# Expert stages over 32 unpadded tiles of sorted token slots, one masked item per (expert, tile), in a hybrid block on one core

## The edit

The slots are no longer padded: 32 tiles of 128 sorted slots (NQ) are gathered once, turned once and kept in `xall`. An item is a pair of an expert and a tile that holds slots of it, at most 32 + 8 - 1 = 39 (NB), and all 39 are always worked on; two registers per item give the expert and the tile. The result of an item is added to `yall` under a mask of the rows that are the expert's, in two VectorE operations (bias, then the matmul's output) in place of one. A tile is scattered when item n + 7 is done, so 32 scatters stand in place of 39; sixteen gathers run ahead in place of eight, and each further gather stands behind a scatter. `yall` is zeroed by GpSimd. On VectorE the list of experts, tiles and masks is made after the slot list (`trow`), not before it; on TensorE the third and fourth chunk of the shared network now stand behind the slot matmuls.

```diff
-        NB, UB = (2 * T + NE * (P - 1)) // P, 8
-        WR = 4
+        NQ = 2 * T // P
+        NB, UB, WR = NQ + NE - 1, 16, 4
...
 (ffn_scalar)
-                if n >= WR:
-                    a.wait_ge(f["b1"], n - WR + 1 + k * RUN["b1"])
-                nc.scalar.activation(xbT[:, n % WR, :], bank[n % 2][:, 0:P], ACT.Copy).then_inc(f["bx"], 1)
+                nc.scalar.activation(xall[:, n * P:(n + 1) * P], bank[n % 2][:, 0:P], ACT.Copy).then_inc(f["bx"], 1)
...
 (ffn_pool)
             def scatter(n):
-                p.wait_ge(f["by"], n + 1 + k * RUN["by"])
+                p.wait_ge(f["by"], 2 * (n + NE) + k * RUN["by"])
...
+            nc.gpsimd.memset(yall, 0.0).then_inc(f["zy"], 1)
...
-            for n in range(NB):
-                if n + UB < NB:
+            for n in range(NQ):
+                scatter(n)
+                if n + UB < NQ:
                     gather(n + UB)
-                scatter(n)
...
 (ffn_vector)
-            nc.vector.tensor_tensor(inb, bcast(blk_b[:], NB), iota_b[:, 1:NB + 1].unsqueeze(1)
-                                    .broadcast_to([P, 2 * NT, NB]), ALU.is_equal).then_inc(f["nx"], 1)
+            nc.vector.tensor_tensor(inb, bcast(blk_b[:], NQ), iota_b[:, 1:NQ + 1].unsqueeze(1)
+                                    .broadcast_to([P, 2 * NT, NQ]), ALU.is_equal).then_inc(f["nx"], 1)
...
+            v.wait_ge(f["ic"], (k + 1) * RUN["ic"])
+            nc.vector.tensor_scalar(trow[:], bank[6][:, 0:NQ], -1.0, 0.0, ALU.add, ALU.max).then_inc(f["tr_i"], 1)
...
+            then(nc.vector.tensor_tensor(part3, past[:].unsqueeze(1).broadcast_to([P, 3, NB, NE]),
+                                         coef[:].unsqueeze(2).broadcast_to([P, 3, NB, NE]), ALU.mult))
+            nc.vector.tensor_reduce(ebf[:], past[:], AX_X, ALU.add).then_inc(f["g"], 1)
+            nc.vector.tensor_reduce(sum3[:], part3, AX_X, ALU.add).then_inc(f["g"], 1)
...
             def result(n):
...
-                v.wait_ge(f["b2"], n + 1 + k * RUN["b2"])
-                nc.vector.tensor_tensor(yrow[:, u, :], bank[4 + n % 2][:, 0:C],
-                                        flat[:, bass.ds(cols_of[n] + (EW - C), C)], ALU.add).then_inc(f["by"], 1)
+                at = v.value_load(tb[0:1, n:n + 1], min_val=0, max_val=NQ * P)
+                tile = yall[:, bass.ds(at, C)]
+                mine = rows_in[:, n:n + 1]
+                if n:
+                    v.wait_ge(f["by"], 2 * n + k * RUN["by"])
+                nc.vector.scalar_tensor_tensor(out=tile, in0=flat[:, bass.ds(cols_of[n] + (EW - C), C)], scalar=mine, in1=tile,
+                                               op0=ALU.mult, op1=ALU.add).then_inc(f["by"], 1)
+                v.wait_ge(f["b2"], n + 1 + k * RUN["b2"])
+                v.wait_ge(f["by"], 2 * n + 1 + k * RUN["by"])
+                nc.vector.scalar_tensor_tensor(out=tile, in0=bank[4 + n % 2][:, 0:C], scalar=mine, in1=tile,
+                                               op0=ALU.mult, op1=ALU.add).then_inc(f["by"], 1)
...
             for n in range(WR - 1):
                 weights(n)
+            (four operations that make rows_in, the masks)
             for c in range(NCH):
+                add_shared(c)
...
 (ffn_tensor)
             shared2(0)
-            shared1(2)
             shared2(1)
...
-            slots(0)
-            slots(1)
-            shared1(3, (0, 1))
-            slots(2)
-            slots(3)
-            shared1(3, (2, 3))
+            for r in range(4):
+                slots(r)
+            shared1(2)
             shared2(2)
+            shared1(3)
             shared2(3)
...
             def layer1(n):
+                at = pe.value_load(tb[0:1, n:n + 1], min_val=0, max_val=NQ * P)
                 pe.wait_ge(f["wc"], n + 1 + k * RUN["wc"])
...
-                                            xbT[:, n % WR, :], start=True, stop=True)
+                                            xall[:, bass.ds(at, P)], start=True, stop=True)
...
             for n in range(NB):
-                if n + 2 < NB:
+                if n + 2 < NQ:
                     turn(n + 2)
                 if n + 1 < NB:
                     layer1(n + 1)
                 layer2(n)
```

More of the change, by code:

```diff
@@ L143, in hybrid_block_kernel @@
         more = w_nat[:, 768:896].rearrange("p (e n) -> p e n", e=NE)
+        cnt = sb("cnt", [P, NE])
+        ends = sb("ends", [P, 2, NE])
+        ends_t = sb("ends_t", [P, 2, NE])
         nblk = sb("nblk", [P, NE])
         endb = sb("endb", [P, NE])
-        begb = sb("begb", [P, NE])
+        coef = sb("coef", [P, 3, NE])
         posn = w_nat[:, 384:512].rearrange("p (n e) -> p n e", n=NT)
@@ L151, in hybrid_block_kernel @@
         past = w_nat[:, 896:896 + NB * NE].rearrange("p (b e) -> p b e", b=NB)
+        part3 = bcr[:].rearrange("p s t -> p (s t)")[:, 0:3 * NB * NE].rearrange("p (w b e) -> p w b e", w=3, b=NB)
+        sum3 = sb("sum3", [P, 3, NB])
         ebf = sb("ebf", [P, NB])
         eb = sb("eb", [P, NB], mybir.dt.int32)
-        spare = sb("spare", [P, NB])
+        tbf = sb("tbf", [P, NB])
+        tb = sb("tb", [P, NB], mybir.dt.int32)
+        rows_in = sb("rows_in", [P, NB])
+        lane_p = sb("lane_p", [P, 1])
         yin = arena[:, 8192:8192 + 2 * NT * C].rearrange("p (q n c) -> p q n c", q=2, n=NT)
-        at = 8192
+        SW = (NQ + 1) * P
+        at = SW
         lane1 = arena[:, at:at + NT * P].bitcast(BF16).rearrange("p (n j) -> p n j", j=P)
         at += NT * P
[L160 to L169, removed]
+        inb = arena[:, at:at + NT * NQ].bitcast(BF16).rearrange("p (n b) -> p n b", b=NQ)
+        at += NT * NQ
+        inb_id = arena[:, at:at + 2 * NT * NQ].bitcast(BF16).rearrange("p (n w b) -> p n w b", w=2, b=NQ)
+        at += 2 * NT * NQ
+        assert at <= 8192
+        xall = arena[:, 0:SW]
+        yall = arena[:, 8192:8192 + SW]
+        at = 8192 + SW
         xrow = arena[:, at:at + UB * C].rearrange("p (s w) -> p s w", s=UB)
         at += UB * C
-        xbT = arena[:, at:at + WR * P].rearrange("p (s w) -> p s w", s=WR)
-        assert at + WR * P <= 8192
+        W1 = FI + NI
+        wst = [arena[:, at + u * W1:at + (u + 1) * W1] for u in range(WR - 1)]
+        wst.append(stage[:].rearrange("p s n c -> p (s n c)")[:, 0:W1])
+        assert at + (WR - 1) * W1 <= 16384
         hbT = conv[:].rearrange("p s h t -> p (s h t)").rearrange("p (s i t) -> p s i t", s=WR, i=NI)
@@ L176, in hybrid_block_kernel @@
                xpad_f[:, 0:NI * CW].rearrange("p (i t) -> p i t", i=NI)]
-        yrow = bcr[:].rearrange("p s t -> p (s t)")[:, 0:UB * C].rearrange("p (s c) -> p s c", s=UB)
-        trow = sb("trow", [P, NB], U32)
-        drow = sb("drow", [P, NB], U32)
+        trow = sb("trow", [P, NQ], U32)
         rows_x = [nc.dram_tensor(f"rows_x{k}", [2 * T, C], F32).ap() for k in range(2)]
@@ L333, in hybrid_block_kernel, with landed, shared_bank @@
         FS = {q: sem(f"f_{q}") for q in (
[L334 to L345, removed]
+            "st", "tr", "xt", "r1", "r1s", "lg", "g", "ge", "ga", "mk", "pf", "nx", "lo", "ic", "tr_i", "eb", "rm", "xw",
+            "l1", "h", "l2", "x", "bt", "bx", "wc", "b1", "bh", "b2", "by", "zy", "so", "dn",
+            *(f"ld{u}" for u in range(UB)), *(f"yl{c}" for c in range(NCH)))}
+        RUN = dict(st=NCH, tr=NCH, xt=NCH, r1=1, r1s=1, lg=1, g=2 * NT + 44, ge=3, ga=3, mk=1, pf=2, nx=4, lo=4, ic=1,
+                   tr_i=1, eb=2, rm=1, xw=32 * NCH, l1=NCH * NI, h=NCH * NI, l2=NCH, x=NCH, yl=16, bt=NQ,
+                   bx=NQ, wc=NB, b1=NB, bh=NB, b2=NB, by=2 * NB, zy=2, so=16 * NQ, dn=2 * NT)
+        def landed(k):
+            return 16 * k * (NQ // UB)
         XB = (0, 1, 6, 7)
+        def shared_bank(c, b):
+            return bank[b][:]
         def ffn_scalar(a, k, ln):
@@ L354, in ffn_scalar, with shared @@
                 nc.scalar.activation(xT[:, cols(c)], bank[XB[c]][:], ACT.Copy).then_inc(f["xt"], 1)
-            for c in range(NCH):
-                if c >= 2:
+            def shared(c, b):
+                if c >= 2 and b == 0:
                     a.wait_ge(f["l2"], c - 1 + k * RUN["l2"])
[L358 to L361, removed]
+                a.wait_ge(f["l1"], c * NI + b + 1 + k * RUN["l1"])
+                nc.scalar.activation(hsT[c % 2][:, b, :], shared_bank(c, b), ACT.Silu,
+                                     bias=b1s[:, b:b + 1]).then_inc(f["h"], 1)
             def x_out(n):
                 a.wait_ge(f["bt"], n + 1 + k * RUN["bt"])
-                if n >= WR:
-                    a.wait_ge(f["b1"], n - WR + 1 + k * RUN["b1"])
-                nc.scalar.activation(xbT[:, n % WR, :], bank[n % 2][:, 0:P], ACT.Copy).then_inc(f["bx"], 1)
+                nc.scalar.activation(xall[:, n * P:(n + 1) * P], bank[n % 2][:, 0:P], ACT.Copy).then_inc(f["bx"], 1)
             def hidden(n):
@@ L376, in hidden @@
                 last.then_inc(f["bh"], 1)
+            for c in range(NCH):
+                for b in range(NI):
+                    shared(c, b)
```

(135 more changed lines are left out.)

## What the kernel has to compute

```python
def _L0_ffn_ref(x, Wr1, br1, Wr2, br2, Ws1, bs1, Ws2, bs2, We1, be1, We2, be2):
    E, K = 8, 2
    xf = x.reshape(-1, Cc)                     # 2048 tokens of 128 numbers
    logits = jax.nn.relu(xf @ Wr1 + br1) @ Wr2 + br2
    gates = jax.nn.softmax(logits, axis=-1)
    tg, ti = jax.lax.top_k(gates, K)
    tg = jax.nn.softmax(tg / K, axis=-1)
    out = jax.nn.silu(xf @ Ws1 + bs1) @ Ws2 + bs2          # the shared network, 128 -> 512 -> 128
    for e in range(E):
        h = jax.nn.silu(xf @ We1[e] + be1[e]) @ We2[e] + be2[e]
        w = jnp.sum(tg * (ti == e), axis=-1)
        out = out + w[:, None] * h
    return out.reshape(Bb, Tt, Cc)
```

## Baseline

| | |
|---|---|
| median of three runs | 839.68 us |
| profiled execution, its own time | 848.29 us |
| its span | 846.4 us |
| TensorE (PE) busy | 675.5 us (80%) |
| VectorE (DVE) busy | 547.5 us (65%) |
| GpSimd (POOL) busy | 400.7 us (47%) |
| gathers (L400), all 78 | 78.0 us, 1000 ns each |
| scatters (L407), all 78 | 79.6 us, 1021 ns each |
| first expert layer: slot list written (L520) | 357.91 us into the span |
| its first transpose of gathered rows on PE (L661) | 370.84 us |
| its first result of a block on DVE (L538) | 375.33 us |
| its first and last scatter start (L407) | 376.44 and 466.28 us |

### Its profile

One profiled execution on the slowest core, in us unless ns is written; L12 is line 12 of the kernel. 1 busy time (PEld: TensorE's weight loads), 2 busy tenths in 40 slices (PEclk: granted clock), 3 DMA queues, 4 the chain that ended last, 5 costly groups with the idle time before them and its releaser, 6 DMA issues.

```text
span 846.4 us, 14555 instructions
## 1 busy us (share of the span) xinstructions
PE 675.5 (80%) x4507; PEld 472.2 (56%) x4507; DVE 547.5 (65%) x1127; ACT 495.0 (58%) x1296; POOL 400.7 (47%) x384
## 2 busy tenths in 40 slices
PE   1577789898998975989887079999999959898870
PEld 1333744443544433689776047666666636797770
DVE  6688389899897985823222657777777758233224
ACT  4377389699695955336555336666666653365550
POOL 4504579689686880057777012222221000577771
PEclk9599589999998996999999559999999969999996
DMA  7700000000000002011112300000000020111124
GB/s 174 210 0 1 0 2 0 1 0 1 0 1 1 0 1 100 1 37 48 50 49 44 99 0 3 1 2 2 2 1 2 2 100 2 29 51 50 49 48 149
DMA packets 25746, 27.77 MB, mean 33 GB/s; under 512 B 6256, under 2 KB 18088, under 8 KB 25674
## 3 DMA queue, kind: packets, MB, share of 16 engines
q1 hardware_dynamic: 20458, 17.29, 6.7%
q0 software_dynamic: 5216, 9.57, 4.5%
HBM read 17.40 MB, written 10.35 MB: 33 GB/s over the span
## 4 chain that ended last, share of the span: by engine, by line
PE 56%; DVE 16%; issue 12%; POOL 7%; DMA 4%; ACT 3%; DVEq 0%; POOLq 0%; SPq 0%; ACTq 0%
PE banks L1594 11%; PE banks L974 7%; POOL results L407 5%; PE banks L605 4%; PE banks L669 4%; PE banks L679 4%; DVE conv L1426 3%; PE banks L1007 3%; PE banks L988 3%; PE banks L1585 3%; PE banks L979 3%; DMA arena<-rows_x,trow 2%; DVE X L574 2%; PE banks L596 2%; DVE st_sum L263 1%
## 5 line engine op out<-in xcount | busy, mean ns | idle before, releaser
L1175 POOL TENSOR_TENSOR conv<-conv,bcr 128x512 f32<-128x512 f32 x128 | 160.5, 1274 | 54.8 <-DVE conv L1426 52.2
L1426 DVE TENSOR_TENSOR_SCAN conv<-decay,banks 128x512 f32<-128x512 f32 x128 | 149.1, 1201 | 13.5 <-PE banks L1594 8.4
L1594 PE MATMUL banks<-conv,ident 128*128 128x512 f32 x256 | 141.5, 635 | 11.8 <-DVE xnT L1433 11.0
L400 POOL DMA_INDIRECT arena<-rows_x,trow x78 | 78.0, 1000 | 134.5 <-DVE trow L520 106.1
L755 ACT ACTIVATE arena<-banks,ngm 128x128 f32<-128x128 f32 (+1 forms) x256 | 86.8, 422 | 70.3 <-DVE ngm L824 70.3
L374 ACT ACTIVATE conv<-banks,arena 128x128 f32<-128x128 f32 x312 | 89.3, 370 | 47.8 <-PE banks L669 47.8
L407 POOL DMA_INDIRECT results<-bcr,drow x78 | 79.6, 1021 | 30.4 <-issue 18.3
L679 PE MATMUL banks<-we,conv 128*128 x624 | 84.7, 279 | 1.5 <-ACT conv L374 1.5
L904 POOL TENSOR_SCALAR arena<-arena,own 128x256 f32<-128x256 f32 x28 | 25.4, 926 | 126.6 <-ACT arena L781 126.6
L1267 ACT ACTIVATE decay<-arena,Am 128x510 f32<-128x510 f32 x128 | 84.6, 710 | 0.0
L538 DVE TENSOR_TENSOR bcr<-banks,we 128x128 f32<-128x128 f32 x78 | 22.7, 291 | 94.6 <-PE banks L679 94.4
(11 more groups left out here) (236 smaller groups left out, 1233.6 us busy)
## 6 DMA issues: line engine op xcount, KB each, us to landing
rows_x<-D SPq DMA_DIRECT2D x16, 256.0 KB, 3.0
arena<-results SPq DMA_DIRECT2D x8, 512.0 KB, 7.0
we<-in_L_ffn_We SPq DMA_DIRECT2D x1, 2048.0 KB
we<-in_L_ffn_We SPq DMA_DIRECT2D x8, 256.0 KB
arena<-rows_x,trow POOLq DMA_INDIRECT x78, 2.6
results<-bcr,drow POOLq DMA_INDIRECT x78, 2.3
X<-in_L_attn_a_x SPq DMA_DIRECT2D x4, 256.0 KB, 3.4
out<-X SPq DMA_DIRECT2D x4, 256.0 KB, 2.3
```

What stands on the lines that cost most here:

```text
L400: nc.gpsimd.indirect_dma_start(xrow[:, u, :], None, rows_x[k], bass.IndirectOffsetOnAxis(ap=trow[:, n:n + 1], axis=0))\
L1175: nc.gpsimd.tensor_tensor(hst[:, u, :], hst[:, u, :], Csb[:, i % 2, :], ALU.mult).then_inc(m3_hc, 1)
L1426: nc.vector.tensor_tensor_scan(hst[:, u, :], decay[:, u, :, :].rearrange("p b t -> p (b t)"), src[:], 0.0, ALU.mult, ALU.add).then_inc(m3_ ...
L1594: nc.tensor.matmul(bank[4 + h][:], ident[:], hst[:, u, :], start=(m == 0 and u < 2), stop=(m == NP - 1 and u >= 2)).then_inc(m3_ns, 1)
```

## Forecast, written ahead of the run

GpSimd's scatter-gather pairs were taken to bound the expert blocks; fewer pairs, less a later start and later first scatter, were to save 6 to 7 us in each of two layers, about 12 us: 828 us, 814 to 844 8 times in 10.

## On the chip

Change in run time: +1.9%.

The changed kernel takes 857.68 us (median of four runs, 855.43 to 861.36) against 839.53 us for the kernel before on the same chip: ratio 1.0194, 95% interval 1.0143 to 1.0244. It is slower.

What follows compares the result with a forecast made beforehand.

Steps and rivals of the forecast that it cites:

- the items stay 39, so TensorE loses only seven transposes: Expert layers, TensorE: 39 items remain, seven transposes go; its early block in the kernel before takes 1.89 us.
- nine items at 1.9 us: End of each expert layer: after the last gather near 440 us, nine items follow; last scatter starts near 459 to 460.
- TensorE never overtook the gathers: Expert layers: gathers 16 to 31 come at 2.65 us each and TensorE was to overtake them.
- The late start: Start of expert layer: list of items behind slot list costs 5 us; first transpose moves from 371 to about 377 us.
- The term for GpSimd: Expert layers: sixteen pairs at about 2.65 us, sixteen scatters at 1.3: some 63 us behind first scatter, against 90 before.
- The rival named: VectorE's loads and adds don't overlap, 2.5 us an item; layers lose 11 us each, about 861 us; slower by over 0.5%: 0.15.

## Looking back

### Why the prediction was wrong

The forecast was 828 us and the kernel takes 857.68. **The main cause is a second register load on TensorE in every item.** With that load left out, and with it the address in a register that it feeds, so that items read fixed tiles, and everything else of the change in place, the kernel took 840.04 us instead of 857.68 (0.9949 of the kernel before, not 1.0194). It lengthens an item on TensorE from 1.90 us to 2.33, and each of the two layers has 39 items. In each layer the last scatter was forecast 6 to 7 us sooner and came 6.3 us later; leaving the load out brought back 7.5 us of that, moving two adds forward, the second cause, 5.2 us, both together 13.8.

- **The step that failed: "the items stay 39, so TensorE loses only seven transposes", and with it nine items at 1.9 us.** The forecast priced the new register loads on VectorE and left out the one that the same diff puts on TensorE, taking 1.89 us a block from the kernel before as TensorE's pace. That kernel already had one load a block, hidden behind matmuls without a hole. A second one is not hidden: put into the kernel before, with an unused value, it took the early blocks from 1.91 to 2.22 us. Neither of the two places tried hides it: with the load moved an item ahead the period stayed at 2.33 us and the hole moved to the second layer's matmuls. So TensorE never overtook the gathers, as the forecast had it: its items stayed at 2.33 us, without a wait for a gather, to the last transpose. The Trainium skill, page "Advanced Engine Details and Errata", section "Sequencer Loop", says that an engine's sequencer pushes engine instructions into a queue and executes control instructions in microcode, and that other engine instructions can be read and queued meanwhile. The trace agrees as far as one load a block goes, which leaves no hole; a second leaves one, and no run here shows what the sequencer does in that time.
- **The late start was mis-sized, 9 us where 6 were forecast.** The list of items took 5.1 us behind the slot list (5 forecast). But the add that frees the bank for the third chunk of the shared network started only at 363.3 us, behind the weight copies and masks too, so TensorE stood idle for 6.54 us, where it had been 2.32 in the kernel before. A whole first layer of the fourth chunk, 3.60 us, was then still to do, which the kernel before had finished ahead of this wait. Behind the idle time the third chunk's 32 matmuls took 6.12 us at a mean granted clock of 0.60, between the levels of 1.2 and 2.4 GHz. In the kernel before, behind 2.3 us of idle time, they took 5.44 us at 0.69 in one trace and 3.81 us at 1.00 in the other, so the lower clock makes up between 0.7 and 2.3 us of the lateness. Moving the two adds in front of the list of items cut the idle time to 0.78 us and the kernel to 849.73 us. This is the second cause, about 8 us.
- **The term for GpSimd was right, once TensorE let it act.** Forecast for sixteen pairs and sixteen further scatters: 63 us from the first to the last scatter. Measured: 70.7 us in the changed kernel, where GpSimd waits some 1.2 us for a result in front of most of the last scatters, and 64.3 us with the load left out.
- **The rival named was the wrong engine.** It had VectorE's two loads and two adds at 2.5 us an item, and so 861 us; that the measured time is near this is chance. VectorE needs 2.0 us (1.85 forecast), which shows only once TensorE's load is gone: TensorE then takes 1.90 us an item for the first eight, about 2.0 from there on.
- **The direction of the idea was right.** With the load left out and the two adds moved forward the kernel took 827.64 us, 0.9818 of the kernel before. What remains of the change, the seven fewer gathers and scatters a layer and the further gathers that run ahead, is worth that much together (no run separates them), and the change as made spends more than it on a load and an order of work. That the figure is near the forecast is chance: the forecast had the late start in it.

A form that keeps the right tile without a load on TensorE was not tried. The quickest form here that does read the right tiles, with the two adds moved alone, is still 0.8% slower than the kernel before.

### What to carry to other kernels

Count register loads per engine and per item, not only on the engine that is expected to be near its limit: one that costs nothing beside enough matmuls says nothing on the second. An extra load in the kernel before cost 0.3 us a block on TensorE and no time at all (842.55 us, ratio 1.0002), since GpSimd set the end; in the changed kernel, where GpSimd has less to do, leaving such a load out brought back the whole loss. When operations are moved behind a result that GpSimd needs early, look for what else waits in the same engine's order: here two adds, ready all along, held TensorE.

### What the runs showed of the hardware

A second register load on TensorE lengthens a block whether its value is used or not: by 0.3 us where nothing uses it, by 0.43 where an address comes from it. Its hole has no name of its own in the profile: the matmul's row puts the wait down to ScalarE, which had long been done. The idle time of the first layer's weight loads, most of it marked "issue", is the row that tells it: 28.6 us in the changed kernel, 27.5 with the unused load in the kernel before, 1.4 without it. Two traces of the unchanged kernel differed by 6.5 us in span (846.4 and 839.9), 5.2 us of it ahead of the first expert layer, so stages were compared from their own start.
